# Starting a block's first expert layer inside the block before it, in a graph convolution and mixture-of-experts kernel

### What is the reference?

```python
def _gcn_conv(h, row, col, ew, dis, W, b):
    xw = h @ W
    norm = dis[row] * ew * dis[col]
    msg = norm[:, None] * xw[row]
    agg = jax.ops.segment_sum(msg, col, num_segments=N)
    agg = agg + (dis * dis)[:, None] * xw
    return agg + b
...
for W, b, g, be in ((W1, b1, ln_g1, ln_b1), (W2, b2, ln_g2, ln_b2)):
    h_res = h
    h = _gcn_conv(h, row, col, ew, dis, W, b)
    h = jax.nn.relu(_layernorm(h, g, be)) + h_res        # with nan_to_num around each step
...
# the experts, on layernorm(x)
w = jax.nn.softmax(feat @ Wr + br, axis=-1)
h = jnp.einsum('bfd,edh->bfeh', x, W1) + b1
h = jax.nn.relu(_bn(h, g1, be1, m1, v1))
h = jnp.einsum('bfeh,ehk->bfek', h, W2) + b2
h = jax.nn.relu(_bn(h, g2, be2, m2, v2))
y = jnp.einsum('bfeh,ehd->bfed', h, Wo) + bo
return jnp.einsum('bfed,fe->bfd', y, w)
...
x = x + gnn(layernorm(x));  x = x + experts(layernorm(x))
```

### What does the change do?

At the end of the last expert of block k, all three engines now also do the first layer of expert 0 of block k + 1; the gates' transposes of a block come behind the second layer of its expert 0. The node chain has one step less: `start_x1` and the statistics behind it move from their own step (beside expert 5) to the end of the step beside expert 4, so that the second norm stands beside expert 5 and the transposes, `hnT_hi`, `hnT_lo` and logits beside expert 6. `hnT_hi` and `hnT_lo` have one buffer each, not two. The tensor `gap` is not used; it only keeps what lies behind it where it was.

```diff
@@ -53,7 +53,7 @@
 PER_BATCH = G // DEG_BATCH
 BANK_GROUPS = 21
 AHEAD = 9
-AT_CONV, AT_VARIANCE, AT_RSTD, AT_GAIN, AT_X1, AT_X1_RSTD, AT_HNT = range(1, NE)
+AT_CONV, AT_VARIANCE, AT_RSTD, AT_GAIN, AT_X1_RSTD, AT_HNT = range(1, NE - 1)
 
 
 def groups_needed(tile):
@@ -205,12 +205,12 @@
     early.close()
 
 
-    hnT_hi = [sb(f"hnT_hi{n}", [128, HALF, BT * T], F32R) for n in range(2)]
-    hnT_lo = [sb(f"hnT_lo{n}", [128, HALF, BT * T], F32R) for n in range(2)]
+    hnT_hi = sb("hnT_hi", [128, HALF, BT * T], F32R)
+    hnT_lo = sb("hnT_lo", [128, HALF, BT * T], F32R)
     hid_hi = [sb(f"hid_hi{n}", [128, HALF, BT * T], F32R) for n in range(2)]
     hid_lo = [sb(f"hid_lo{n}", [128, HALF, BT * T], F32R) for n in range(2)]
     hid = sb("hid", [128, HALF, BT * T])
-    assert 9 * HALF * BT * T * 4 >= LIVE
+    gap = sb("gap", [128, LIVE // 4 - 7 * HALF * BT * T])
     acc = [sb(f"acc{n}", [128, BT, D]) for n in range(2)]
     w_hi = [sb(f"w_hi{n}", [128, NE, HALF, D], F32R) for n in range(3)]
     w_lo = [sb(f"w_lo{n}", [128, NE, HALF, D], F32R) for n in range(3)]
@@ -549,9 +549,9 @@
                              scale=brstd[:, t:t + 1]).then_inc(s_hn2, 1)
 
         def hnT_high(k):
-            n, par = B2[k][1], k % 2
+            n = B2[k][1]
             act.wait_ge(s_hnT, k + 1)
-            a.activation(hnT_hi[par][:, :, 0:n * T], psN[:, :, 0:n * T], ACT.Copy).then_inc(s_hnT_hi, 1)
+            a.activation(hnT_hi[:, :, 0:n * T], psN[:, :, 0:n * T], ACT.Copy).then_inc(s_hnT_hi, 1)
 
         def exponentials(k):
             n = B2[k][1]
@@ -580,15 +580,16 @@
         norm_x1(0)
         hnT_high(0)
         act.wait_ge(s_par, 1)
+        exponentials(0)
+        for m in range(HALF):
+            hidden_half(0, m, 0, 0, m)
         for k in range(NB2):
-            exponentials(k)
-            for m in range(HALF):
-                hidden_half(k, m, 0, 0, m)
-            gates_T(k)
             node = k + 1 < NB2
             for e in range(NE):
                 for m in range(HALF):
                     hidden_half(k, 4 * e + 2 + m, 1, e, m)
+                if e == 0:
+                    gates_T(k)
                 if node and e == AT_RSTD:
                     root(NB1 + 2 * (k + 1) + 1)
                 if node and e == AT_X1_RSTD:
@@ -598,6 +599,10 @@
                 if e + 1 < NE:
                     for m in range(HALF):
                         hidden_half(k, 4 * (e + 1) + m, 0, e + 1, m)
+                elif node:
+                    exponentials(k + 1)
+                    for m in range(HALF):
+                        hidden_half(k + 1, m, 0, 0, m)
                 if node and e == AT_RSTD:
                     norm(1, k + 1)
                 if node and e == AT_X1_RSTD:
@@ -761,13 +766,13 @@
             return last
 
         def logits(k):
-            n, par = B2[k][1], k % 2
+            n = B2[k][1]
             pe.wait_ge(s_hnT_lo, k + 1)
             pe.wait_ge(s_wr_lo, 1)
             for t in range(n):
                 ts = slice(t * T, (t + 1) * T)
                 for f in range(HALF):
-                    last = three(psN[:, 0, t * NE:(t + 1) * NE], hnT_hi[par][:, f, ts], hnT_lo[par][:, f, ts],
+                    last = three(psN[:, 0, t * NE:(t + 1) * NE], hnT_hi[:, f, ts], hnT_lo[:, f, ts],
                                  wr_hi[:, f, :], wr_lo[:, f, :], False, f == 0, f == HALF - 1)
             last.then_inc(s_logit, 1)
 
@@ -786,10 +791,10 @@
             last.then_inc(s_gbo, 1)
 
         def hidden(k, idx, l, e, m):
-            w, n, par = B2[k][1] * T, k * 4 * NE + idx, k % 2
+            w, n = B2[k][1] * T, k * 4 * NE + idx
             if n >= 2:
                 pe.wait_ge(s_hid_free, n + 1)
-            src_hi, src_lo = (hnT_hi[par], hnT_lo[par]) if l == 0 else (hid_hi[0], hid_lo[0])
+            src_hi, src_lo = (hnT_hi, hnT_lo) if l == 0 else (hid_hi[0], hid_lo[0])
             ms = slice(m * 128, (m + 1) * 128)
             for f in range(HALF):
                 last = three(psH[:, m, 0:w], src_hi[:, f, 0:w], src_lo[:, f, 0:w], w_hi[l][:, e, f, ms],
@@ -803,19 +808,24 @@
         logits(0)
         pe.wait_ge(s_w_lo, PIECES)
         at = LEAD * C
+        pe.wait_ge(s_hnT_lo, 1)
+        for m in range(HALF):
+            hidden(0, m, 0, 0, m)
         for k in range(NB2):
             node = k + 1 < NB2
-            pe.wait_ge(s_hnT_lo, k + 1)
-            for m in range(HALF):
-                hidden(k, m, 0, 0, m)
-            transpose_gates(k)
             for e in range(NE):
                 pe.wait_ge(s_hid_lo, k * 4 * NE + 4 * e + 2)
                 for m in range(HALF):
                     hidden(k, 4 * e + 2 + m, 1, e, m)
+                if e == 0:
+                    transpose_gates(k)
                 if e + 1 < NE:
                     for m in range(HALF):
                         hidden(k, 4 * (e + 1) + m, 0, e + 1, m)
+                elif node:
+                    pe.wait_ge(s_hnT_lo, k + 2)
+                    for m in range(HALF):
+                        hidden(k + 1, m, 0, 0, m)
                 edges(1, at, reach(k, e))
                 at = reach(k, e)
                 if e == 0:
@@ -1225,9 +1235,9 @@
             dve.wait_ge(s_x1, k + 1)
 
         def hnT_low(k):
-            n, par = B2[k][1], k % 2
+            n = B2[k][1]
             dve.wait_ge(s_hnT_hi, k + 1)
-            v.tensor_tensor(hnT_lo[par][:, :, 0:n * T], psN[:, :, 0:n * T], hnT_hi[par][:, :, 0:n * T].bitcast(F32),
+            v.tensor_tensor(hnT_lo[:, :, 0:n * T], psN[:, :, 0:n * T], hnT_hi[:, :, 0:n * T].bitcast(F32),
                             ALU.subtract).then_inc(s_hnT_lo, 1)
 
         def logits_less_max(k):
@@ -1298,14 +1308,18 @@
             node = k + 1 < NB2
             nn = B2[k + 1][1] if node else 0
             finish_gates(k)
-            for m in range(HALF):
-                low_half(k, m, 0, m)
+            if k == 0:
+                for m in range(HALF):
+                    low_half(0, m, 0, m)
             for e in range(NE):
                 for m in range(HALF):
                     low_half(k, 4 * e + 2 + m, 1, m)
                 if e + 1 < NE:
                     for m in range(HALF):
                         low_half(k, 4 * (e + 1) + m, 0, m)
+                elif node:
+                    for m in range(HALF):
+                        low_half(k + 1, m, 0, m)
                 edges(at, reach(k, e))
                 at = reach(k, e)
                 if node and e == AT_HNT:
@@ -1321,8 +1335,6 @@
                     block_rstd(nn, s_stat, NB1 + 2 * (k + 1) + 1)
                 if node and e == AT_GAIN:
                     gain_and_shift(1, k + 1)
-                if node and e == AT_X1:
-                    start_x1(k + 1)
                 if node and e == AT_X1_RSTD:
                     block_rstd(nn, s_stat2, NB1 + 2 * (k + 1) + 2)
                 for u in range(pairs[k]):
@@ -1340,7 +1352,7 @@
                     clean_conv(nn)
                 if node and e == AT_GAIN:
                     relu_and_residual(1, k + 1)
-                if node and e == AT_X1:
+                    start_x1(k + 1)
                     block_stats(nn, acc[1 - par])
                 if node and e == AT_HNT:
                     logits_less_max(k + 1)
```

### What does the profiler show before the change?

How to read it: one execution, slowest core, us unless ns; L and a number is a source line. 1 busy time by engine, 2 the same in 40 slices (tenths; PEclk the granted TensorE clock), 3 DMA queues, 4 the chain that set the end, 5 groups by cost and what they waited for, 6 DMA issues and landing times.

```text
span 1391.5 us, 15753 instructions
## 1 busy us (share of the span) xinstructions
PE 1134.4 (82%) x5120; PEld 839.5 (60%) x5120; DVE 814.5 (59%) x2108; ACT 414.2 (30%) x681; POOL 804.0 (58%) x825
## 2 busy tenths in 40 slices
PE   1663777677787889865889889989989999999798
PEld 0552343443444344322378878878878887888687
DVE  7933447546354364333657847856757775785644
ACT  0441010110101000000134444445444534545655
POOL 3405777777777777746777737646646673650000
PEclk9996676876758655656599999989999999999989
DMA  4006444444444334325333333232232232321000
GB/s 131 1 8 191 136 135 147 149 133 135 133 133 133 105 114 119 109 76 141 114 103 99 99 96 99 84 103 84 85 116 76 85 106 76 91 69 39 0 12 12
DMA packets 69583, 134.85 MB, mean 97 GB/s; under 512 B 14479, under 2 KB 44246, under 8 KB 69502
## 3 DMA queue, kind: packets, MB, share of 16 engines
q0 software_dynamic: 37632, 102.81, 25.6%
q1 hardware_dynamic: 31870, 31.02, 7.1%
HBM read 120.74 MB, written 13.03 MB: 96 GB/s over the span
## 4 chain that ended last, share of the span: by engine, by line
PE 37%; POOL 19%; DVE 15%; issue 11%; DMA 9%; ACT 8%; DVEq 0%; SPq 0%; ACTq 0%; POOLq 0%
POOL ring L457 18%; PE psH L760 14%; PE psE L713 11%; DMA ring<-table,srcs 8%; PE psY L760 6%; ACT hid L572 4%; DVE onehot L1088 3%; PE psH L640 2%; ACT hid_hi L575 2%; DVE agg L1112 1%; PE psN L760 1%; DVE hid_lo L1259 1%; DVE acc L1336 1%; PE psN L785 1%; PE psN L732 1%
## 5 line engine op out<-in xcount | busy, mean ns | idle before, releaser
L457 POOL DMA_INDIRECT ring<-table,srcs x784 | 774.8, 988 | 368.5 <-issue 213.5
L713 PE MATMUL psE<-ring,onehot 128*128 128x256 f32 x1568 | 567.0, 493 | 150.4 <-DMA ring<-table,srcs 129.9
L713 PEld LDWEIGHTS psE<-ring,onehot 128*128 128x128 f32 x1568 | 329.6, 235 | 376.6 <-issue 257.5
L1259 DVE TENSOR_TENSOR hid_lo<-hid,hid_hi 128x512 fp32r<-128x512 f32 (+1 forms) x224 | 140.6, 634 | 190.6 <-ACT hid_hi L575 190.4
L572 ACT ACTIVATE hid<-psH,hid_b,hid_s 128x512 f32<-128x512 f32 (+1 forms) x224 | 162.3, 725 | 227.7 <-PE psH L760 210.1
L1112 DVE SCALAR_TENSOR_TENSOR agg<-psE,mask_lo,agg 128x256 f32 x112 | 54.0, 482 | 288.1 <-PE psE L713 286.2
L1088 DVE TENSOR_SCALAR onehot<-iota,dm,ew 128x128 f32<-128x128 f32 x784 | 217.3, 360 | 7.7 <-PE psE L713 7.4
L760 PE MATMUL psY<-w_hi,hid_hi 128*128 128x256 f32 x400 | 123.2, 308 | 17.7 <-DVE hid_lo L1259 17.7
L575 ACT ACTIVATE hid_hi<-hid 128x512 fp32r<-128x512 f32 (+1 forms) x224 | 131.1, 585 | 7.1
L760 PE MATMUL psY<-w_hi,hid_lo 128*128 128x256 f32 x400 | 115.2, 288 | 0.0
L760 PE MATMUL psY<-w_lo,hid_hi 128*128 128x256 f32 x400 | 115.1, 288 | 0.0
(11 more groups left out here) (198 smaller groups left out, 1054.9 us busy)
## 6 DMA issues: line engine op xcount, KB each, us to landing
ring<-table,srcs POOLq DMA_INDIRECT x784, 2.8
acc<-in_L_ffn_W SPq DMA_DIRECT2D x16, 256.0 KB, 4.3
hn<-in_x SPq DMA_DIRECT2D x6, 512.0 KB, 8.3
table<-agg SPq DMA_DIRECT2D x6, 512.0 KB, 5.3
resid<-hc SPq DMA_DIRECT2D x5, 512.0 KB, 3.2
table<-t2st SPq DMA_DIRECT2D x5, 512.0 KB, 3.1
acc<-in_L_ffn_Wo SPq DMA_DIRECT2D x8, 256.0 KB, 4.2
acc<-in_x SPq DMA_DIRECT2D x4, 512.0 KB, 7.0
```

Source lines behind the costliest of these rows:

```text
L457: p.indirect_dma_start(ring[:, n % RING, :], None, table[layer], bass.IndirectOffsetOnAxis(ap=srcs[:, col:col + 1], axis=0)).then_inc(s_ga ...
L713: q.matmul(psE[:, m % 2, 0:D], onehot[:, n % RING, :], ring[:, n % RING, :], start=c == 0, stop=c == C - 1).then_inc(s_used, 1)
L1259: v.tensor_tensor(hid_lo[l][:, m, 0:w], hid[:, m, 0:w], hid_hi[l][:, m, 0:w].bitcast(F32), ALU.subtract).then_inc(s_hid_lo, 1)
```

### How fast was the old version?

| | before |
|---|---|
| time, median of 3 runs | 1391.5 us (1389.78 to 1399.25) |
| profiled execution: its time, its span | 1393.37 us, 1391.5 us |
| granted TensorE clock, mean over the span | 0.834 |
| busy over the span: TensorE, VectorE, ScalarE, GpSimd | 82%, 59%, 30%, 58% |
| expert stage, block 0 (3 tiles, with edges) | 708 to 810 us |
| blocks 1, 2, 3, 4 (4 tiles, with edges) | 810 to 923, to 1040, to 1152, to 1262 us |
| blocks 5, 6 (3 tiles, no edges) | 1262 to 1331, to 1391.5 us |
| busy in 1040 to 1152: TensorE, VectorE, ScalarE, GpSimd | 106.04, 80.01, 51.68, 70.02 us |
| one expert on TensorE in block 3, by the chain of waits: four hidden halves, edges, output product | 5.5, 3.5 to 3.9, 2.9 us |

### What was predicted before the run?

The prediction took TensorE as almost filled (busy 106.0 of 112 us in the fourth block), losing time at six block boundaries. 70 us added less 40 us gave +30, taken as +26 for overlap: 1418 us, range 1385 to 1440.

### Did it help?

Change in run time: +4.3%.

The changed kernel takes 1454.68 us (median of 4 runs, 1449.04 to 1456.75), the kernel before 1390.64 us beside it: ratio 1.0429, 95% interval 1.0389 to 1.0468, so 4.3% slower (that is the recorded ratio; the two medians alone give 1.046). The profiled execution took 1454.79 us with a span of 1453.0 us.

What follows compares the result with a forecast made beforehand.

Steps and rivals of the forecast that it cites:

- The wait for hnT_lo: Before the logits, behind expert 6: TensorE has 2.9 us of work against about 8.7 us; 5.8 us in five boundaries, 2.5 in one.
- The wait behind norm_x1: First layer of expert 7 needs the hidden buffer that ScalarE frees only after norm_x1: about 3 us a boundary added.
- start_x1 behind the residual step: VectorE gets start_x1 and the statistics right before hid_lo of expert 5: about 3.5 us of wait added.
- The boundary: Six block boundaries: 2.75 us of matmuls between producer and user take away 3.7 us waits and 3 us slow clock each, 40 us.
- The clock behind the new waits: Matmuls behind the added waits: the prediction listed only waits there and no slow-clock cost.
- The waits as a whole: Added waits of 5 x 5.8 + 2.5 + 6 x 6.5 = 70 us, against boundary waits of about 3.7 us each removed.
- The discount of 4 us for overlapping waits: Some added waits would overlap, so the sum of +30 us was taken as +26.
- the sum of +30 us: Whole kernel: 70 us of added waits less 40 us won back at the boundaries, before the overlap discount.

### Why was the prediction right about the side and the waits, and wrong about the size?

The main cause of the measured loss (1390.64 to 1454.68 us): the last steps of the next block's node chain (norm_x1, hnT_hi, hnT_lo, logits) used to stand around expert 7, behind which no further first layer was issued. One expert earlier, they stand in front of the first layer of expert 7, or behind it, in the fixed order of ScalarE and VectorE. That gives TensorE two new waits at the end of each block, for hnT_lo ahead of the logits and for the hidden buffer ahead of expert 7's first layer, and the matmuls behind each of these run at half clock, for 3.5 to 11 us. In all, TensorE waited 38 us more, and its same matmuls took 23 us longer at a lower granted clock. Moving the logits and norm_x1 behind the work that they blocked took away 54.6 us of the 64 us; moving the node chain alone, with the first layer left where it was, cost even more (1472.99 us).

- **The wait for hnT_lo was predicted as 5.8 us in five boundaries and 2.5 us in the last, 31.5 us.** Right: the trace has 31.4 us in 6 waits, of 5.1 to 6.6 us and one of 2.4 us. It was read from the order of instructions: hnT_hi, two halves on ScalarE, hid_lo, the edges, hnT_lo, against one output product of 2.9 us on TensorE. (The terms that were named add up to 8.5 us, not to the 8.7 us stated; and 3.4 us of this wait were there before, so 28.0 us are new.) With the logits behind the next second layer the kernel gained 33 us.
- **The wait behind norm_x1 was predicted as 3 us a boundary, 18 us.** Right in the main: the wait of TensorE for ScalarE's hid grew from 9.4 to 25.2 us, by 15.8 us, in five of the six boundaries. With norm_x1 later it was 9.2 us again, and the kernel gained 26 us.
- **start_x1 behind the residual step was predicted to cost 3.5 us a block, 21 us.** The waits are there: 17.5 us in six waits ahead of expert 5's output product, from 0.2 to 5.5 us. That the new place makes the kernel slower is not shown. With three of VectorE's passes left out, these waits came to 3.3 us and the changed kernel took 13 us less; but with the same passes left out the kernel before also took 13 us less, and its waits for hid_lo ahead of output products fell from 17.7 to 6.3 us. The passes had held up TensorE at their old place too, in good part ahead of the last expert's output product, that is, in the waits that were counted as the boundary's.
- **The boundary was predicted to give back 40 us: 22 us of waits and 18 us of slow clock.** The size came out, and in part for another reason. The waits for hid_lo at the six boundaries were 19.7 us before (9.5 us ahead of the last expert's output product, 10.2 us behind the next first layer), so not most of the 17.7 us, and 1.3 us after; the slow clock there, about 22 us by the granted clocks, went altogether. But the matmuls put between producer and user did only part of it. With the node chain alone moved the kernel took 1472.99 us, with the early first layer as well 1454.68 us: the early layer is worth 18 us. Most of the waits ahead of the last output product went with the node chain alone. That the total agrees is partly luck.
- **The clock behind the new waits was put at nothing. This is the step that failed.** The sum took 18 us of slow clock as won back at the boundaries and charged none for the matmuls behind the waits that it added. Measured: TensorE's busy time for the same matmuls rose by 22.9 us (633.83 to 656.76 us), and the mean granted clock of the expert stage fell from 0.96 to 0.92. Since about 22 us went at the boundaries, the slow matmuls behind the new waits cost about 45 us (an estimate from these two). Behind an idle time of 4.3 us the first layer of expert 7 ran for 5.5 us at a granted clock of 0.50; behind one of 5.6 us the logits and the second layer ran for 10.7 us at 0.50. At full clock the logits took 2.6 us and a layer 2.75 us. With both the logits and norm_x1 moved back behind the work that they held up, the busy time was 633.98 us again.
- **The waits as a whole were a little over-priced.** The sum had 70 us added and 22 us removed, 48 us net, and the traces show 38 us.
- **The discount of 4 us for overlapping waits** can't be told from noise: the two moves, made alone, gave 33 and 26 us, and together 54.6 us.

So the sum of +30 us becomes: 10 us less wait than predicted, and 23 us of clock added where 18 us were taken off, a swing of 41 us, which makes +61 us; the two profiled spans differ by 61.5 us. The forecast of 1418 us and its upper end of 1440 us both rest on leaving out the clock behind the new waits.

The Trainium skill, TensorE: Matmul & The Clock Gate, Part 1 (What's actually happening; Wait — 56ns, not 53.3ns?), has the half-rate state as the default that activity releases, and gives 426.7 ns from start to start for 512 columns there. The trace agrees: at 0.50, behind the changed kernel's wait of 4.3 us at 1160, matmuls of 512 columns start 0.43 us apart (1167.04, 1167.47, 1167.90 us). At a granted clock of 1.00 the same matmuls start 0.23 us apart (1157.34, 1157.57, 1157.80 us).

What stays open: the kernel with both moves is still 0.56% (0.28 to 0.84%) slower than the kernel before. It keeps 19.9 us of waits ahead of output products, 17.3 us of them ahead of expert 5's, and 13.1 us for hid_lo ahead of hidden layers, where the kernel before had 17.7 and 13.6 us. A way to place start_x1 elsewhere was not tried.

### What carries over to other kernels?

When a step moves to another place in a loop of in-order engines, write down for each engine what now stands in front of it and behind it: an instruction that waits at the head of a queue holds up ready work behind it, and that work's user pays. Price a wait of TensorE of some microseconds as the wait and the slow matmuls behind it, and do so for the waits that a change adds as well as for those that it removes; here 38 us more of waits came with 23 us more of busy time. What a moved step costs at its new place can be what it cost at the old one, so a control with the same step removed from the old kernel belongs beside every such test.

### What did the runs show of the hardware?

The clock cost went with the waits, for the same amount of work. Three kernels with the same matmuls in the expert stage had busy times of 633.83 us (waits of 46.2 us), 656.76 us (84.4 us) and, with the logits and norm_x1 moved, 633.98 us (51.2 us), with mean granted clocks of 0.96, 0.92 and 0.96. That waits of 4 to 6 us cost this much, while after one of 1.25 us inside a block the next layer took 3.04 us at a granted clock of 1.00, had not been expected. Waits of about 2.1 us went either way: the layer behind one in the kernel before, at 982 us, fell to half clock, and the layer behind one in the changed kernel, at 1007 us, did not.

A wait is not the only thing that stood ahead of a fall. In the kernel before, TensorE did the logits at the end of block 3, matmuls of 8 columns each, at a granted clock of 1.00, and the first layer of block 4, which followed them without a wait, fell to 0.50 (windows: span, busy time and instructions of PE, PEld, DVE, ACT and POOL, granted clock, DMA share, GB/s):

```profile
1144.49:1147.09 2.60, 2.60 (x27) 2.60 (x25) 1.08 (x3) 0.00 (x0) 1.08 (x2) 1.00 0.40 96
1147.40:1150.80 3.40, 3.40 (x9) 2.63 (x8) 0.99 (x6) 1.23 (x3) 0.00 (x0) 0.50 0.43 149
```
